# Two halves of 8 batches, one a stage ahead of the other, in a two-layer block with attention and experts

### What is the reference?

```python
    def _L0_ffn_ref(hidden_states, w_red, wg, W1, b1, W2, b2):
        ...
        logits = x_red @ wg_n.T
        gates = jax.nn.softmax(logits, axis=1)
        scores = jnp.max(gates, axis=1)
        idx = jnp.argmax(gates, axis=1)
        h = jnp.einsum('nc,ech->neh', x, W1) + b1[None]
        h = jnp.take_along_axis(h, idx[:, None, None], axis=1)[:, 0, :]
        h = jax.nn.gelu(h, approximate=False)
        o = jnp.einsum('nh,ehc->nec', h, W2) + b2[None]
        ...
    def _L1_xattn_ref(q_encodings, k_encodings, v_encodings, mask, W_q, b_q, W_k, b_k, W_v, b_v, W_o, b_o):
        ...
        scores = jnp.einsum('bhqd,bhkd->bhqk', q, k) / jnp.sqrt(jnp.float32(DK))
        scores = jnp.where(mask, jnp.float32(-1000000000.0), scores)
        attn = jax.nn.softmax(scores, axis=-1)
        ctx = jnp.einsum('bhqk,bhkd->bhqd', attn, v)
        ...
    def _L1_ffn_ref(hidden_states, gate_w, w13_weight, w2_weight):
        ...
        gu = jnp.einsum('th,eih->tei', x, w13_weight)
        gate, up = (gu[..., :INTER], gu[..., INTER:])
        act = jax.nn.silu(gate) * up
        act = act * combine[:, :, None]
        out = jnp.einsum('tei,ehi->th', act, w2_weight)
        ...
    x = x + jnp.tanh(g_xattn[0]) * _L0_xattn_ref(ctx_1024, _layernorm(x, axis=-1))
    x = x + jnp.tanh(g_ffn[0]) * _L0_ffn_ref(_layernorm(x, axis=-1), ...)
    x = x + jnp.tanh(g_xattn[1]) * _L1_xattn_ref(_layernorm(x, axis=-1), ctx_1024, ctx_1024, mask_1x1xSxS2_bk1, ...)
    x = x + jnp.tanh(g_ffn[1]) * _L1_ffn_ref(_layernorm(x, axis=-1), ...)
```

### What was edited?

All stages but attention are issued half by half: 8 batches go through the path sums, then the other 8, and so on through both sets of experts (`H` is the half, `j` counts half and expert). Between the parts of one half, each engine's program has parts of the other half's previous or next stage: the layernorm, router and first expert steps of half 0 stand among the path sums and layernorm of half 1; two score products and the layernorm of half 0 stand among the experts of half 1; the output projection of half 0 stands in the last pair of attention, and that of half 1 among the experts of stage 4. The stage 2 weights are loaded after the first half's path sums, not after both. The output is stored by halves. PSUM banks and SBUF areas are dealt out anew: in stage 2 the hidden units have 2 banks instead of 4, in stage 4 the outputs of half 0 have one. The output bias of attention goes in by a matmul before the projection, not by an add on VectorE. The core of the diff, the parts of TensorE and VectorE above all:

```diff
...
+
...
+            sp.wait_ge(x_ps, 1)
             sp.dma_start(W1, w1.rearrange("e c h -> c e h")).then_inc(in_w1, 16)
             sp.dma_start(W2, w2).then_inc(in_w1, 16)
...
+            sp.wait_ge(x_ps, 2)
             sp.dma_start(W13, w13).then_inc(in_w13, 16)
             sp.dma_start(W2B, w2b).then_inc(in_w13, 16)
...
-                    last = pe.matmul(PS[64 * h:64 * h + NQ, 5 + half, 128 * (t % 4):128 * (t % 4) + 128],
-                                     Mk[0:KC, c, b, :], nat[half][0:KC, b % 8, c, :],
+                    last = pe.matmul(PS[64 * h:64 * h + NQ, 5 + H, 128 * (t % 4):128 * (t % 4) + 128],
+                                     Mk[0:KC, c, b, :], nat[H][0:KC, b % 8, c, :],
                                      start=False, stop=(c == NC - 1), skip_group_check=True)
-                return last
-
-
-            for c in range(NC // 2):
-                path_sums(c, 0)
-                path_sums(c, 1)
-            for c in range(NC // 2, NC):
-                last = path_sums(c, 0)
-            last.then_inc(x_ps, 1)
-
-            pe.wait_ge(wg_r, 1)
-            pe.transpose(PS[0:16, 3, 0:8], wgn[0:8, :], C("ident")[0:8, 0:8]).then_inc(wg_t, 1)
-            for c in range(NC // 2, NC):
-                last = path_sums(c, 1)
-            last.then_inc(x_ps, 1)
-
...
+                        x = 4 * (j - 2 * NE) + 2 * a + up
+                        before = user_before(HB, x)
+                        if before is not None and before % 2:
+                            pe.wait_ge(h_mul, before // 2 + 1)
+                        if before is not None and before % 2 == 0:
+                            pe.wait_ge(h_act, 4 * NE + before // 2 + 1)
+                        pe.matmul(PS[:, HB[x], 0:448], W13[:, e, 256 * up + 128 * a:256 * up + 128 * a + 128], tokens(H),
+                                  start=True, stop=True).then_inc(u_ps if up else h_ps, 1)
+
+            def outputs_of(j):
+
+                e, w = j % NE, W2 if j < 2 * NE else W2B
+                before = user_before(OUTB, j)
+                if before is not None:
+                    pe.wait_ge(o_add, before + 1)
+                if j == 2 * NE:
+                    pe.wait_ge(lg_cp, 3)
+                if j == 3 * NE:
+                    pe.wait_ge(lg_cp, 4)
+                if j < 2 * NE:
+                    pe.wait_ge(h_act, 2 * j + 2)
+                else:
+                    pe.wait_ge(h_mul, 2 * (j - 2 * NE) + 2)
                 for t in range(4):
                     for a in range(2):
-                        last = pe.matmul(PS[:, 6 + th, 128 * t:128 * t + 128], gT[:, i % 3, a, 128 * t:128 * t + 128],
+                        last = pe.matmul(PS[:, OUTB[j], 128 * t:128 * t + 128], gT[:, j % 3, a, 128 * t:128 * t + 128],
                                          w[:, 2 * e + a, :], start=(a == 0), stop=(a == 1))
                 last.then_inc(o_ps, 1)
 
-            def hidden_a(i):
...
+
+            pe.wait_ge(in_nat, 16)
+            for c in range(NC):
+                path_sums(0, c)
+            pe.wait_ge(in_nat2, 16)
+            for c in range(5):
+                path_sums(1, c)
+            pe.wait_ge(wg_r, 1)
+            pe.transpose(PS[0:16, 3, 0:8], wgn[0:8, :], C("ident")[0:8, 0:8]).then_inc(wg_t, 1)
+            transposes(2, 0)
+            for c in range(5, 8):
+                path_sums(1, c)
+            reduced(0)
+            for c in range(8, 10):
+                path_sums(1, c)
+            logits_1(0)
+            for c in range(10, NC):
+                path_sums(1, c)
+
+            hidden_1(0)
+            for j in range(10):
+                hidden_1(j + 1)
+                if j == 1:
+                    transposes(2, 1)
+                if j == 2:
+                    reduced(1)
+                if j == 3:
+                    logits_1(1)
+                if j == 4:
+                    bias_turn(0)
+                if j == 5:
+                    bias(0)
+                    pe.wait_ge(live_r, 1)
+                    pe.transpose(PS[0:13, 4, 0:56], sm[0:56, 576:589], C("ident")[0:56, 0:56]).then_inc(live_t, 1)
+                if j == 7:
+                    pe.wait_ge(live_f, 1)
+                    pe.transpose(PS[0:1, 4, 64:77], sm[0:13, 592:593], C("ident")[0:13, 0:13]).then_inc(live_t, 1)
+                if j == 8:
+                    bias_turn(1)
+                if j == 9:
+                    bias(1)
+                    transposes(3, 0)
+                outputs_of(j)
+            hidden_1(11)
+            queries(0)
+            outputs_of(10)
+            hidden_1(12)
+            outputs_of(11)
+            pe.wait_ge(live_ok, 1)
+            live = pe.value_load(live_i[0:1, 0:1], min_val=1, max_val=NC)
+            pe.wait_ge(b2_add, 2)
+            scores(0, 0)
+            hidden_1(13)
+            outputs_of(12)
+            hidden_1(14)
+            outputs_of(13)
+            scores(0, 1)
+            hidden_1(15)
+            outputs_of(14)
+            outputs_of(15)
+            pe.wait_ge(o_add, 15)
+            pe.matmul(PS[:, 2, :], C("zero")[0:1, :], C("ones")[0:1, 0:1].to_broadcast([1, 512]), start=True, stop=True)
+            for u in range(NT):
+                if u + 2 < NT:
+                    scores(0, u + 2)
+                if u == 1:
+                    transposes(3, 1)
+                if u >= 2:
+                    turn(0, u - 2)
+                if u:
+                    products(0, u - 1)
+                if u == NT - 1:
+                    pe.wait_ge(a_fin, 1)
+                    pe.wait_ge(a_min, NT)
+                    out_blocks(0).then_inc(a_tps, 1)
+                turn_p(0, u)
+                if u == 1:
+                    queries(1)
+            pe.wait_ge(a_oT, 1)
+            pe.wait_ge(a_oT2, 1)
+            project_out(0).then_inc(wo_ps, 1)
+            turn(0, NT - 2)
+            products(0, NT - 1)
+            turn(0, NT - 1)
+
...
+            transposes(4, 0)
+            logits_2(0)
+            hidden_2(16)
+            for j in range(16, 4 * NE):
+                if j + 1 < 4 * NE:
+                    hidden_2(j + 1)
+                if j == 16:
+                    pe.wait_ge(a_fin, 2)
+                    out_blocks(1).then_inc(a_tps, 1)
+                if j == 17:
                     pe.wait_ge(a_oT, 2)
-                if t == 4:
                     pe.wait_ge(a_oT2, 2)
-                last = pe.matmul(PS[:, 4 + t // 4, 128 * (t % 4):128 * (t % 4) + 128],
-                                 oT[:, 2 * t:2 * t + 2, :].rearrange("p b q -> p (b q)"), pair[:, 0:128], start=True, stop=True)
-                if t % 4 == 3:
-                    last.then_inc(wo_ps, 1)
-
-
...
+                dve.tensor_scalar(outputs_T(H, 1, 0), outputs(1, 0), pair[0:64, 128:129], None, ALU.add)
+                return dve.tensor_scalar(outputs_T(H, 1, 1), outputs(1, 1), pair[0:64, 129:130], None, ALU.add)
...
+            add_half(0, x_ps, 5, tg[:, 0:1], 1)
+            layernorm(2, 0)
+            for c in range(5, NC):
+                masks(1, c)
+            route_1(0)
+            add_half(1, x_ps, 6, tg[:, 0:1], 2)
+            layernorm(2, 1)
...
+            experts_add(0)
+            experts_add(1)
+            experts_add(2)
+            dve.wait_ge(in_mask, 32)
+            link(dve.tensor_scalar(cap[0:112], msk8[0:112], 0.5, MAXV, ALU.is_lt, ALU.mult))
+            route_1(1)
+            experts_add(3)
+            link(dve.scalar_tensor_tensor(cap[0:112], msk8[0:112], -1e9, cap[0:112], ALU.mult, ALU.add))
+            link(dve.tensor_reduce(sm[0:56, 576:588], cap[0:56].rearrange("p (c k) -> p c k", c=NC), AX, ALU.max))
+            link(dve.tensor_scalar(sm[0:56, 576:588], sm[0:56, 576:588], 0.0, None, ALU.is_gt))
+            link(dve.tensor_reduce(sm[0:56, 588:589], sm[0:56, 576:588], AX, ALU.max))
+            dve.tensor_scalar(sm[0:56, 588:589], sm[0:56, 588:589], 0.5, None, ALU.is_lt).then_inc(live_r, 1)
+            experts_add(4)
+            bias_add(0)
+            experts_add(5)
+            dve.wait_ge(live_t, 1)
+            dve.tensor_reduce(sm[0:13, 592:593], PS[0:13, 4, 0:56], AX, ALU.max).then_inc(live_f, 1)
+            experts_add(6)
+            experts_add(7)
+            layernorm(3, 0)
+            dve.wait_ge(live_t, 2)
+            link(dve.tensor_tensor(sm[0:1, 596:609], PS[0:1, 4, 64:77], C("late")[0:1, 0:13], ALU.mult))
+            link(dve.tensor_reduce(sm[0:1, 612:613], sm[0:1, 596:609], AX, ALU.max))
+            dve.tensor_copy(live_i[0:1, 0:1], sm[0:1, 612:613]).then_inc(live_ok, 1)
+            experts_add(8)
+            bias_add(1)
+            experts_add(9)
+            query_blocks(0)
+            experts_add(10)
+            experts_add(11)
+            capped_max(0)
+            experts_add(12)
+            experts_add(13)
+            capped_max(1)
+            experts_add(14)
+            experts_add(15)
+            layernorm(3, 1)
+            capped_max(2)
```

(187 more changed lines are left out.)

641 lines of the change are left out of this document (300 added, 341 removed).

### Where does the old version spend its time?

The page is one execution under the profiler, slowest core; times in us unless marked ns, Lnnn a source line. Parts: engine busy times, 40 slices in busy tenths (PEclk is TensorE's granted clock), DMA queues, the critical chain, the costliest instruction groups (busy, mean ns, idle before and its releaser), DMA issues.

```text
span 540.5 us, 7106 instructions
## 1 busy us (share of the span) xinstructions
PE 374.7 (69%) x2427; PEld 241.2 (45%) x2427; DVE 339.5 (63%) x979; ACT 212.0 (39%) x374; POOL 78.8 (15%) x88
## 2 busy tenths in 40 slices
PE   1599486688983060000697999986788757999996
PEld 0244233344440040000494676763576545577664
DVE  4643168799992288888665233948889064754553
ACT  2278265678874030000451433331378523222221
POOL 9000013244441000000000000000576200000000
PEclk9999796555555585555698599995699865999999
DMA  9969788633455533310005600000000000000001
GB/s 276 381 211 296 190 197 181 157 129 136 155 152 131 130 141 131 133 68 0 1 2 171 250 1 1 1 1 0 1 2 2 2 3 0 2 1 0 1 1 34
DMA packets 36024, 49.62 MB, mean 92 GB/s; under 512 B 4239, under 2 KB 33408, under 8 KB 35600
## 3 DMA queue, kind: packets, MB, share of 16 engines
q1 hardware_dynamic: 35984, 49.12, 30.3%
HBM read 37.94 MB, written 5.88 MB: 81 GB/s over the span
## 4 chain that ended last, share of the span: by engine, by line
PE 41%; DVE 31%; DMA 9%; ACT 7%; SPq 6%; issue 5%; POOL 1%; DVEq 0%; ACTq 0%; POOLq 0%
PE PS L606 10%; SPq L398 6%; PE PS L616 5%; DVE mrow L1060 4%; PE PS L578 4%; DMA dist<-CA 4%; PE PS L775 4%; DVE R L1040 4%; PE PS L777 4%; DVE mrow L1062 4%; PE PS L495 3%; DVE PS L1028 3%; PE PS L502 2%; PE PS L731 2%; DVE e L1066 2%
## 5 line engine op out<-in xcount | busy, mean ns | idle before, releaser
L1128 DVE SCALAR_TENSOR_TENSOR X<-PS,sm,X 128x128 f32<-128x128 f32 x128 | 36.0, 343 | 35.8 <-PE PS L606 35.6
L511 PEld LDWEIGHTS PS<-R,cst 128*128 128x128 f32 x138 | 33.3, 299 | 49.0 <-DVE R L1040 38.7
L436 POOL TENSOR_TENSOR diff<-R 128x188 f32<-128x188 f32 x70 | 35.0, 499 | 115.3 <-DVE PS L1033 114.6
L511 PE MATMUL PS<-R,cst 128*128 128x1 f32 x138 | 38.8, 350 | 15.0 <-DVE R L1040 8.3
L1040 DVE TENSOR_TENSOR_SCAN R<-PS,R 128x188 f32<-128x188 f32 x70 | 42.1, 602 | 5.3 <-ACT R L818 5.3
L564 PE MATMUL PS<-HS,cst 128*128 128x456 f32 x4 | 3.4, 1008 | 58.2 <-DVE HS L1072 58.2
L495 PE MATMUL PS<-CA,cst 128*64 128x376 f32 x128 | 29.4, 539 | 20.7 <-ACT CA L805 12.7
L447 POOL TENSOR_TENSOR CA<-CA,mrun 112x2000 f32<-112x2000 f32 x8 | 28.2, 3531 | 102.8 <-DVE mrun L1214 102.8
L1019 DVE TENSOR_SCALAR CA<-PS,st 128x376 f32<-128x376 f32 x32 | 19.3, 609 | 36.9 <-PE PS L502 24.7
L965 ACT ACTIVATE CA<-PS 128x448 f32<-128x448 f32 x32 | 17.4, 544 | 57.8 <-PE PS L777 54.6
L884 ACT ACTIVATE HS<-Eb,cst 128x896 f32<-128x896 f32 x12 | 12.4, 1042 | 63.2 <-DVE Eb L1077 62.2
(11 more groups left out here) (178 smaller groups left out, 773.6 us busy)
## 6 DMA issues: line engine op xcount, KB each, us to landing
VM<-in_ctxT SPq DMA_DIRECT2D x8, 752.0 KB, 10.3
CA<-in_ctx SPq DMA_DIRECT2D x1, 6000.0 KB
R<-in_ctx SPq DMA_DIRECT2D x1, 6000.0 KB
dist<-CA SPq DMA_DIRECT2D x32, 165.4 KB
R<-dist SPq DMA_DIRECT2D x7, 661.5 KB, 9.1
VM<-R SPq DMA_DIRECT2D x56, 82.2 KB, 2.2
CA<-in_ctxT SPq DMA_DIRECT2D x4, 752.0 KB, 11.5
VM<-in_ctxT SPq DMA_DIRECT2D x4, 744.0 KB, 8.1
```

Of the source, the lines that this page charges most:

```text
L436: pool.tensor_tensor(slot(diff[:, (t - 1) // 2 % 3], t - 1), Rv[:, t - 1, 1:SW], Rv[:, t - 1, 0:BR], ALU.subtract).then_inc(v_g, 1)
L511: pe.matmul(PS[:, 7, t:t + 1], C("shift"), Rv[:, t, BR:BR + 1], start=True, stop=True).then_inc(w_shift, 1)
L1128: ins = dve.scalar_tensor_tensor(X[:, 4 * th + t, :], PS[:, 6 + th, 128 * t:128 * t + 128], cf[:, 4 * th + t, e:e + 1], X[:, 4 * th + t, : ...
```

### How long did it take before?

| | |
|---|---|
| time, median of 3 runs | 539.04 us (538.77 to 539.75) |
| the profiled execution: its own time, and its span | 542.36 us, 540.5 us |
| PE, DVE, ACT busy over the span | 69%, 63%, 39% |
| PE, DVE, ACT busy in 320 to 345 us (experts, stage 2) | 25.00, 12.52, 8.90 us of 25.00 |
| PE, DVE, ACT busy in 372 to 442 us (attention) | 50.52, 48.65, 35.91 us of 70.00 |
| PE, DVE, ACT busy in 484 to 541 us (experts, stage 4) | 51.31, 26.55, 11.27 us of 57.00 |
| granted TensorE clock in the same three stretches | 1.00, 0.82, 0.98 |

### What was expected?

The prediction took TensorE to bound the expert stages and waits between stages the rest. Gains of 17 and 14 us less 3 start stage 4 about 28 us earlier; after stage 4's losses it took 25, giving 514 us, range 503 to 526.

### Did it help?

The kernel now needs 1.4% more time.

The changed kernel takes 547.48 us (546.8 to 548.9, 4 runs), the kernel before 539.39 us (538.77 to 541.09, 4 runs): a ratio of 1.0143 with an interval of 1.011 to 1.0175. It is 1.4% slower, where I had forecast 514 us. The profiled execution has a span of 545.3 us, against 540.5. That of the kernel before took 542.36 us, 3 us above its median, so the two profiles show 4.8 of the 8.1 us.

What follows compares the result with a forecast made beforehand.

Steps and rivals of the forecast that it cites:

- The weights' load is hidden, 8 us kept ahead of the first experts: Before stage 2: asking for weights after half 0 hides the load; about 8 us kept of waits of 8.08 and 3.52 us.
- Stage 2 carries 8 us more of TensorE work and 3 us of stalls: First experts: score products, transposes, queries and bias add about 8 us; with 3 us of stalls, stage ends some 3 us later.
- 20 us are gained at the front of attention: Between stage 2 and attention: first two pairs already capped; 17 us gained, net of the 3 us lost before.
- a layernorm before the third pair: At the front of attention: this layernorm takes back part of the gain there; no separate size given.
- 3 us are lost inside attention to the normalising of half 0: Inside attention: normalising half 0 costs 3 us.
- Stage 4 waits 8 us for one half's layernorm and not 21.5: Between attention and stage 4: only one half's layernorm, transpose and copy, some 8 us, instead of 21.5; 14 us gained.
- Stage 4 has 4 us more of TensorE work and 4 us of stalls: Stage 4: 4 us more TensorE work, some 4 us of first-half stalls from VectorE; store by halves returns half a microsecond.
- The other side: Both expert stages: VectorE bursts starve TensorE to half clock, their 140 us grow by a quarter, 545 us; chance of slower 0.04.
- The last sum: Whole kernel: stage 4 begins about 28 us earlier, less its added work and stalls; net 21 to 28 us, 25 taken.

### Why was the prediction wrong?

The prediction was 514 us, faster with a chance of 0.95; measured were 547.48 us, 8.1 us slower than the kernel before.

The main cause: each half's layernorm, router and finish were put into queues that work in order, in the midst of the other half's stage, and each such piece is a chain through VectorE and ScalarE that the stage cannot run without. The overlap saved 30.6 us at the joints between stages and cost 37.4 us inside them. Three pieces were measured alone: the square root of the layernorms 13.0 us (534.50 us without it, while the kernel before gained only 1.2 us by the same edit), the choice of experts in stage 4 10.5 us (536.97 us without it, of which the profile shows 7.9 us in that stage), and the finish of half 0 (normalising, turning its blocks, output projection), which stands ahead of the last attention pair's own work, 7.9 us (539.57 us with that pair first and all work kept). Each of them alone is about as large as the whole loss or larger. Of the square root's share, 8.2 us by the profile lie at the joint ahead of attention, as savings that didn't come, and not inside a stage. The three were not taken away together, so their sum isn't measured. Stage 2 also has two PSUM banks for the hidden units, where the kernel before has four; what that costs by itself is open.

Point by point:

- *The weights' load is hidden, 8 us kept ahead of the first experts.* The wait is gone; this part became 4.9 us shorter. The mechanism was right, the size 3 us too large.
- *Stage 2 carries 8 us more of TensorE work and 3 us of stalls.* It became 10.7 us longer. That the sum came out is luck, as its split was wrong: TensorE's busy time there grew by 4.8 us (at a clock of 0.95, against 0.90), and 6.2 us are idle time, 5.3 us of it waits for Gelu, some of them behind ScalarE's table loads.
- *20 us are gained at the front of attention.* It was 13.6 us. The step that failed is "a layernorm before the third pair": I counted what the layernorm takes back and left out that its root stands in ScalarE's queue behind the exponential of the pair before and a table load, a wait of 5.6 us. Without the root this wait is gone and the joint is 8.2 us shorter.
- *3 us are lost inside attention to the normalising of half 0.* It was 11.9 us. I added up the operations and didn't follow the order of the queues: the last pair's transposes stand behind that finish on TensorE, and one operation of it took 3.3 us beside GpSimd. With the pair's own work first, the stretch went from 20.8 to 8.3 us.
- *Stage 4 waits 8 us for one half's layernorm and not 21.5.* It was 9.6 us: right in the mechanism, and near in size.
- *Stage 4 has 4 us more of TensorE work and 4 us of stalls.* It grew by 14.8 us. TensorE's busy time grew by 7.4 us: 5.6 us are added work (output projection of half 1 with its bias 3.4, turned blocks 0.9, transposes and router products the rest), and 1.9 us the half clock behind the longest stall (3.07 and 3.64 us for an output and a hidden group that take 1.78 and 3.01 us at full clock). Ahead of its steady pace TensorE is idle for 8.9 us, 8.4 us more than before; the store by halves gave back 1.1 us. The mis-sized term is the stalls, forecast at 4 us: router and layernorm were named, but not the length of the router's chain. It is 31 operations that wait for each other, most of 0.17 to 0.19 us, against 0.18 to 0.23 us at full width. Its length hardly depends on the width, and it comes twice: 13.4 us of VectorE's time instead of 7.4.
- *The other side: bursts of VectorE work starve TensorE in both expert stages, the time is 545 us.* This is nearly what came, at 547 us. But I gave it 4 chances in 100, and expected it by way of the clock. So the number is near by luck. The clock did not fall as described there: in the two expert stages it was 0.95 and 0.95, against 0.90 and 0.96 before, and over the span 0.784 against 0.771. The stages grew by 25.5 us together, by idle time and added work. When spare matmuls of 128 rows brought the clock to 1.00 in the first 17 us of stage 4, the kernel took 546.55 us, but the clock was lower later in the stage, so that run doesn't price a full clock.

The last sum was loose as well: my terms gave 20.5 us, and I took 25.

The error behind these points is one: the waits of the kernel before gave what would be saved, but what would be lost was added up as work, without following a chain through the queues. For stage 2 I expected VectorE nearly as full as TensorE and still booked only 3 us of stalls; VectorE was busy there for 44.6 of 74.4 us and TensorE for 68.2, and yet TensorE waited for 6.2 us. A busy share says nothing of a chain of 5 to 7 us in a stage whose buffers last for about one expert step, 3.3 us in stage 2 and 4.8 us in stage 4.

### What carries over to other kernels?

When two parts of the work are interleaved in queues that run in order, write down for each moved piece what stands behind it in every queue, and compare the length of its whole chain, its waits for other engines included, with what the stage's buffers hold; a free share of an engine doesn't tell. Cutting small dependent operations into two halves nearly doubles their cost (13.4 us instead of 7.4 here), and two parts at different stages make ScalarE swap tables (19 loads instead of 8). Put the part that is late first in each queue: that alone, with no work removed, gave back 7.9 us.

### What did the runs show of the hardware?

- A VectorE `tensor_scalar` of 112x256 in SBUF took 3.3 us when it started 0.4 us after a GpSimd operation of 3.53 us on SBUF; it ended 0.15 us after that operation. With GpSimd idle, two of them took 0.62 us. A VectorE operation that read PSUM, and a `tensor_reduce` on SBUF that ran beside GpSimd for a part of its time, kept their 2.23 and 2.24 us. That the two engines collide at SBUF is my reading; it was not tried by itself.
- While TensorE ran spare matmuls of one row without a pause ahead of the third attention pair, its granted clock fell from 1.00 (366.8 to 370.5 us) to half, 0.60 on the mean of 370.5 to 374.4. Ahead of stage 4 it stayed at 0.50 through 445.0 to 452.2 us, with TensorE busy for 7.20 of 7.20 us. Matmuls of 128 rows in the same place were followed by a clock of 1.00 (443.1 to 460 us). Those of one row multiply zeros by ones, and those of 128 rows an identity by weights, so whether the rows or the values matter isn't shown. The Trainium skill, "TensorE: Matmul & The Clock Gate", section "What's actually happening", says that the clock follows how busy TensorE has recently been; with busy time as the profile counts it, this case's trace does not agree.
- The granted clock of a stage that wasn't touched differed between executions: in stage 2 it was 0.95 in the changed kernel and with the last pair first, 0.98 with either kind of spare matmuls and 1.00 without the choice of experts in stage 4. Stage 2 took 74.4, 72.8 and 71.1 us, so a difference of 3 us between two profiles is to be laid beside the medians.
